# Two graph layers over a 4096-node adjacency matrix: which queues load the quarters of the matrix, how many buffers x has, and when the first tile's rows are loaded

## What was changed

Three things are altered. First, a quarter's four pieces are split from its fourth quarter on: SyncE (SP) issues two and ScalarE (ACT) issues two, where SP issued all four; ScalarE's issues stand in its program after `norm1` and after `high_h1T` of a tile. Second, x has four buffers in the prologue in place of two; SP loads the pairs 2 and 3 of x ahead of the first quarter, and the second and third quarter come after later pairs of x. Third, GpSimd loads the rows of the first tile pair before it stores the last two own parts, and waits for those two stores after that. Loops of ScalarE, SP and VectorE are written out for this, and ScalarE runs one square root of a constant at the start.

```diff
+XR = 4
-        xin = early(6, 0, 4 * D).rearrange("p (b d) -> p b d", b=2)
+        xin = [early(i, at, 2 * D) for i in (6, 14) for at in (0, 2 * D)]
...
+        def x_rows(eng, k):
+            for a in range(UN):
+                eng.dma_start(xin[k % XR][a * UP:(a + 1) * UP, :], x_v[a, k]).then_inc(x_in[k % XR], 16)
+        def adj_rows(eng, n, parts):
+            if n >= 3:
+                eng.wait_ge(bits_ready, n - 2)
+            for a in parts:
+                eng.dma_start(halves[n % 3][a * UP:(a + 1) * UP, :].rearrange("p (e c) -> p e c", e=2),
+                              adj_v[n // UN, n % UN, a]).then_inc(stage_in[n % 3], 16)
...
@@ SP @@
-            for n in range(3):
-                adj_rows(n)
-            with sp.Fori(0, NP2 - 1) as i:
-                for b in range(2):
-                    sp.wait_ge(h_ready, i * 2 + b + 1)
-                    for a in range(UN):
-                        sp.dma_start(xin[a * UP:(a + 1) * UP, b, :], ...).then_inc(x_in[b], 16)
+            x_rows(sp, 2)
+            x_rows(sp, 3)
+            adj_rows(sp, 0, range(UN))
+            for k in range(XR, NK):
+                sp.wait_ge(h_ready, k - XR + 1)
+                x_rows(sp, k)
+                if k in (XR, XR + 2):
+                    adj_rows(sp, (k - XR) // 2 + 1, range(UN))
             for n in range(3, 2 * NT):
-                adj_rows(n)
+                adj_rows(sp, n, range(UN // 2))
...
@@ GpSimd @@
-            with pool.Fori(0, NP2) as i:
+            with pool.Fori(0, NP2 - 1) as i:
                 for b in range(2):
-                    pool.wait_ge(own_ready, (i * 2 + b) * 2 + 2)
-                    pool.dma_start(own_d[...], ownA[:, b, :]).then_inc(own_out[b], 16)
-            for b in range(2):
-                pool.wait_ge(own_out[b], 16 * NP2)
+                    store_own(i * 2 + b, b)
...
+            for b in range(2):
+                pool.wait_ge(own_out[b], 16 * (NP2 - 1))
             row(0, 0)
             row(0, 1)
+            for b in range(2):
+                store_own(NK - 2 + b, b)
+            for b in range(2):
+                pool.wait_ge(own_out[b], 16 * NP2)
             store_x1(0, 0)
...
@@ ACT @@
+            x_rows(act, 0)
+            x_rows(act, 1)
             act.wait_ge(consts, 4)
+            nc.scalar.activation(std1[:, :], eps[:, :], ACT.Sqrt)
...
             highs(NK - 1, 1)
+            for n in range(3, 9):
+                adj_rows(act, n, range(UN // 2, UN))
...
+            for t in range(NT - 2):
+                norm1(t, t % 2)
+                if 2 * t + 9 < 2 * NT:
+                    adj_rows(act, 2 * t + 9, range(UN // 2, UN))
+                high_h1T(t, t % 2)
+                if 2 * t + 10 < 2 * NT:
+                    adj_rows(act, 2 * t + 10, range(UN // 2, UN))
+                copy_wh(t, t % 2, t // 2)
```

More of the change, by code:

```diff
@@ L206, in build @@
         wa_step = sem("wa_step")
-        x_in = [sem(f"x_in{i}") for i in range(2)]
+        x_in = [sem(f"x_in{i}") for i in range(XR)]
         dve_step = sem("dve_step")
@@ L319, in _ @@
                              .rearrange("p a d -> p (a d)")).then_inc(watt_in, 16)
-            def adj_rows(n):
-                if n >= 3:
-                    sp.wait_ge(bits_ready, n - 2)
-                for a in range(UN):
-                    sp.dma_start(halves[n % 3][a * UP:(a + 1) * UP, :].rearrange("p (e c) -> p e c", e=2),
-                                 adj_v[n // UN, n % UN, a]).then_inc(stage_in[n % 3], 16)
-            for n in range(3):
-                adj_rows(n)
-            with sp.Fori(0, NP2 - 1) as i:
-                for b in range(2):
-                    sp.wait_ge(h_ready, i * 2 + b + 1)
[L335 to L338, removed]
+            x_rows(sp, 2)
[6 more added lines that the diff above has]
+                    adj_rows(sp, (k - XR) // 2 + 1, range(UN))
             for n in range(3, 2 * NT):
-                adj_rows(n)
+                adj_rows(sp, n, range(UN // 2))
             sp.wait_ge(sr_ready, NJ)
@@ L432, in _, with store_own @@
             nc.gpsimd.tensor_copy(diag[:, :].rearrange("p (n e) -> p e n", e=2), diagf).then_inc(consts, 1)
-            with pool.Fori(0, NP2) as i:
+            def store_own(k, b):
+                pool.wait_ge(own_ready, k * 2 + 2)
+                pool.dma_start(own_d[bass.ds(k, 1)].rearrange("o p d -> p (o d)"), ownA[:, b, :]).then_inc(own_out[b], 16)
+            with pool.Fori(0, NP2 - 1) as i:
                 for b in range(2):
-                    pool.wait_ge(own_ready, (i * 2 + b) * 2 + 2)
-                    pool.dma_start(own_d[bass.ds(i * 2 + b, 1)].rearrange("o p d -> p (o d)"),
-                                   ownA[:, b, :]).then_inc(own_out[b], 16)
-            for b in range(2):
-                pool.wait_ge(own_out[b], 16 * NP2)
+                    store_own(i * 2 + b, b)
             def row(k, e):
@@ L646, in _ @@
         def _(act):
-            for b in range(2):
-                for a in range(UN):
-                    act.dma_start(xin[a * UP:(a + 1) * UP, b, :], x_v[a, b]).then_inc(x_in[b], 16)
+            x_rows(act, 0)
+            x_rows(act, 1)
             act.wait_ge(consts, 4)
+            nc.scalar.activation(std1[:, :], eps[:, :], ACT.Sqrt)
             def stds(k):
@@ L660, in norm @@
                 for e in range(2):
-                    last = nc.scalar.activation(h[:, b, e * D:(e + 1) * D], xin[:, b, e * D:(e + 1) * D], ACT.Relu,
+                    last = nc.scalar.activation(h[:, b, e * D:(e + 1) * D], xin[k % XR][:, e * D:(e + 1) * D], ACT.Relu,
                                                 bias=shift[:, e:e + 1], scale=rstd[:, e:e + 1])
@@ L689, in _ @@
             nc.scalar.activation(wext[:, 0, :, :], w_raw, ACT.Copy, scale=WSCALE).then_inc(ab_high, 1)
[L690 to L695, removed]
+            for k in range(2, NK):
+                stds(k)
+                highs(k - 2, k % 2)
+                norm(k, k % 2)
+                high_hT(k, k % 2)
             highs(NK - 2, 0)
             highs(NK - 1, 1)
+            for n in range(3, 9):
+                adj_rows(act, n, range(UN // 2, UN))
             def norm1(t, e):
@@ L702, in norm1 @@
                 act.wait_ge(norm1_ready, t + 1)
-                if not isinstance(t, int) or t >= 2:
+                if t >= 2:
                     act.wait_ge(h1T_ready, t - 1)
@@ L715, in copy_wh @@
                 act.wait_ge(wh_mm_ready, t + 1)
-                if not isinstance(k, int) or k:
+                if k:
                     act.wait_ge(wh_out[e], k * 16)
                 nc.scalar.activation(wh[:, e, :], ps_w[:, 0:D], ACT.Copy, scale=VSCALE / WSCALE).then_inc(wh_ready, 1)
-                nc.scalar.activation(sr[:, bass.ds(t, 1), :], ps_w[:, D:E1].unsqueeze(1), ACT.Copy,
+                nc.scalar.activation(sr[:, t:t + 1, :], ps_w[:, D:E1].unsqueeze(1), ACT.Copy,
                                      scale=1.0 / WSCALE).then_inc(sr_ready, 1)
[L722 to L737, removed]
+            for t in range(NT - 2):
[6 more added lines that the diff above has]
+                copy_wh(t, t % 2, t // 2)
             def signs(gr, q, some=4, rest=False):
@@ L782, in last_exps @@
                                      ACT.Exp).then_inc(exp_ready, 1)
-            high_h1T(NT - 3, 1)
-            copy_wh(NT - 3, 1, NK - 2)
             norm1(NT - 2, 0)
@@ L842, in _, with variances @@
             dve.sem_inc(mm_free, 4)
-            def variances(k, b, i):
-                dve.wait_ge(x_in[b], (i + 1) * 16 * UN)
+            def variances(k):
+                dve.wait_ge(x_in[k % XR], (k // XR + 1) * 16 * UN)
                 for e in range(2):
-                    last = nc.vector.bn_stats(stats[:, e, :], xin[:, b, e * D:(e + 1) * D])
+                    last = nc.vector.bn_stats(stats[:, e, :], xin[k % XR][:, e * D:(e + 1) * D])
                 last.then_inc(dve_step, 1)
@@ L882, in outputs @@
                                                    ALU.mult, ALU.subtract).then_inc(mm_free, 1)
-            variances(0, 0, 0)
+            variances(0)
             factors(0)
-            variances(1, 1, 0)
+            variances(1)
             factors(1)
@@ L923, in _, with pair @@
             dve.wait_ge(ab_ready, 4)
[L925 to L934, removed]
+            def pair(k):
+                variances(k)
+                low_hT(k - 1, 1 - k % 2)
+                factors(k)
+                outputs(k - 2, k % 2, k // 2 - 1)
+            for k in range(2, NK - 2):
+                pair(k)
             def to_bits(n):
@@ L1000, in _ @@
             turn(0)
-            two_pairs(NP2 - 2)
+            pair(NK - 2)
+            pair(NK - 1)
             low_hT(NK - 1, 1)
```

## The program it belongs to

```python
h = jnp.maximum(_layernorm(x, axis=-1), 0.0)
x = x + _L0_gnn_ref(h, adj, W_self, b_self, W_nb, b_nb, W_comb, b_comb)
h = jnp.maximum(_layernorm(x, axis=-1), 0.0)
x = x + _L1_gnn_ref(h, adj, W, a_l, a_r)

def _L0_gnn_ref(x, adj, ...):                 # mean over neighbours
    mask = (adj > 0).astype(x.dtype)
    deg = jnp.sum(mask, axis=1, keepdims=True)
    agg = mask @ x / jnp.maximum(deg, 1.0)
    combined = jnp.concatenate([x @ W_self + b_self, agg @ W_nb + b_nb], axis=-1)
    return jax.nn.relu(combined @ W_comb + b_comb)

def _L1_gnn_ref(H, A, ...):                   # attention over neighbours, 4 heads
    Wh = (H @ W).reshape(n, N_HEADS, D_K)
    sl = jnp.einsum('nhd,hd->nh', Wh, a_l)
    sr = jnp.einsum('nhd,hd->nh', Wh, a_r)
    e = leaky_relu(sl[:, :, None] + sr.T[None, :, :], negative_slope=0.2)
    e = jnp.where((A + jnp.eye(n) > 0)[:, None, :], e, -jnp.inf)
    alpha = softmax(e, axis=2)
    return jax.nn.elu(jnp.einsum('nhm,mhd->nhd', alpha, Wh).reshape(n, OUT_DIM))
```

## The kernel as it stood

| what | before |
| --- | --- |
| time, median of 3 runs (lowest to highest) | 927.12 us (921.49 to 929.98) |
| profiled execution: its own time, span of its trace | 926.83 us, 925.3 us |
| TensorE matmul / VectorE / ScalarE / GpSimd busy | 88% / 75% / 61% / 16% of the span |
| median from issue to landing of a 256 KB piece of the adjacency matrix (256 pieces) | 9.5 us |
| HBM read, written | 98.17 MB, 16.85 MB |

### Its profile

How to read it: one execution, slowest core, us unless ns; L and a number is a source line. 1 busy time by engine, 2 the same in 40 slices (tenths; PEclk the granted TensorE clock), 3 DMA queues, 4 the chain that set the end, 5 groups by cost and what they waited for, 6 DMA issues and landing times.

```text
span 925.3 us, 27005 instructions
## 1 busy us (share of the span) xinstructions
PE 810.1 (88%) x10789; PEld 730.2 (79%) x10789; DVE 697.0 (75%) x1339; ACT 563.1 (61%) x838; POOL 148.0 (16%) x253
## 2 busy tenths in 40 slices
PE   5697488888778788886999999999999999999995
PEld 3243476677667677775999999999999999999995
DVE  3588265555556556646888899988999889998884
ACT  3464021112112111216899999899998999989992
POOL 0011335333433345351000000000000000000000
PEclk9799879999999999997999999999999999999998
DMA  9446989999999999973104201141011221111011
GB/s 202 122 139 173 234 199 255 251 250 255 254 249 252 258 261 263 281 166 89 36 24 91 46 0 45 46 84 29 23 46 46 51 47 38 46 46 24 22 23 34
DMA packets 91104, 115.65 MB, mean 125 GB/s; under 512 B 62608, under 2 KB 64464, under 8 KB 91056
## 3 DMA queue, kind: packets, MB, share of 16 engines
q1 hardware_dynamic: 80096, 93.56, 42.1%
q0 software_dynamic: 9936, 20.86, 8.5%
q10 hardware_dynamic: 1024, 0.66, 0.3%
HBM read 98.17 MB, written 16.85 MB: 124 GB/s over the span
## 4 chain that ended last, share of the span: by engine, by line
PE 34%; DMA 26%; DVE 18%; ACT 10%; SPq 5%; issue 5%; DVEq 0%; POOL 0%; ACTq 0%; POOLq 0%
DMA stage<-in_adj 22%; ACT stage L749 7%; PE ps_x L613 7%; PE ps_a L613 7%; PE ps_t L613 7%; SPq L326 4%; PE ps_w L613 4%; PE ps_h L613 4%; DVE stage L1046 3%; DVE bits L941 3%; DMA mask<-in_x 2%; DVE stage L1036 2%; DVE stage L1056 2%; PE ps_t L561 1%; PE ps_t L563 1%
## 5 line engine op out<-in xcount | busy, mean ns | idle before, releaser
L561 PE MATMUL ps_t<-g,mask 128*128 128x257 f16 x1024 | 237.9, 280 | 2.9 <-DVE mask L948 2.9
L563 PE MATMUL ps_t<-g,mask 128*128 128x256 f16 x1024 | 237.4, 279 | 0.0
L749 ACT ACTIVATE stage<-rows,sr 128x1024 int8<-128x1024 f32 x192 | 204.1, 1168 | 5.7 <-PE ps_w L613 5.7
L749 ACT ACTIVATE stage<-bits,sr 128x1024 int8<-128x1024 f32 x192 | 204.3, 1168 | 2.5 <-PE ps_w L613 2.5
L1046 DVE SCALAR_TENSOR_TENSOR stage<-stage,mask 128x1024 int32<-128x1024 int32 x128 | 156.2, 1220 | 21.3 <-ACT stage L749 20.7
L613 PE MATMUL ps_x<-g,stage 128*128 128x130 f16 x2048 | 158.9, 220 | 9.6 <-DVE stage L1056 4.6
L613 PE MATMUL ps_t<-g,stage 128*128 128x130 f16 x2048 | 158.8, 219 | 0.0
L613 PE MATMUL ps_a<-g,stage 128*128 128x130 f16 x2048 | 158.4, 219 | 0.0
L941 DVE TENSOR_SCALAR bits<-stage 128x2048 uint8<-128x2048 int32 x64 | 78.9, 1232 | 100.2 <-DMA stage<-in_adj 100.0
L613 PEld LDWEIGHTS ps_x<-g,stage 128*128 128x128 fp8e4 x2048 | 127.5, 97 | 11.5 <-issue 11.4
L613 PEld LDWEIGHTS ps_t<-g,stage 128*128 128x128 fp8e4 x2048 | 127.7, 98 | 0.2
(11 more groups left out here) (129 smaller groups left out, 817.2 us busy)
## 6 DMA issues: line engine op xcount, KB each, us to landing
stage<-in_adj SPq DMA_DIRECT2D x256, 256.0 KB, 9.5
own_scratch<-mask POOLq DMA_DIRECT2D x16, 256.0 KB, 2.7
rows<-in_x POOLq DMA_DIRECT2D x128, 32.0 KB, 7.5
rows<-own_scratch POOLq DMA_DIRECT2D x32, 128.0 KB, 8.0
x_scratch<-late POOLq DMA_DIRECT2D x32, 128.0 KB, 7.7
bits<-s_scratch SPq DMA_DIRECT2D x8, 512.0 KB, 4.1
rows<-s_scratch SPq DMA_DIRECT2D x8, 512.0 KB, 4.9
late<-x_scratch SPq DMA_DIRECT2D x16, 256.0 KB, 3.2
```

Of the source, the lines that this page charges most:

```text
L561: nc.tensor.matmul(ps_t32[e][:, 0:D + 1], at, g[:, 2 * kk + b, D:2 * D + 1], start=kk + b == 0, stop=kk == NK - 1 and b == 1, skip_group_c ...
L563: last = nc.tensor.matmul(ps_t32[e][:, 0:D], at, g[:, 2 * kk + b, 0:D], start=False, stop=kk == NK - 1 and b == 1, skip_group_check=True)
L749: nc.scalar.activation(sign_bytes(sgn, k, b), srow[gr % 2], ACT.Sign, bias=sr[:, 2 * k + b, H + gr // NS:H + gr // NS + 1]).then_inc(act_s ...
```

## Timing with the edit

Change in run time: -5.3%.

The changed kernel took 872.91 us (median of 4 runs, 870.67 to 875.46) beside 924.31 us for the kernel before in the same comparison (median of 4 runs). The ratio is 0.9473, with a 95% interval of 0.9394 to 0.9552: about 49 us, or 5.3%, less. The profiled execution took 872.05 us, with a span of 870.5 us. In all that follows medians and ranges are of all executions, while ratios take only a kernel's faster ones (within 1.5% of its fastest), so the two differ where its times spread widely.

What follows compares the result with a forecast made beforehand. The prediction took DMA transfers to set the aggregation stage's pace. It summed 9.7 us from the prologue, 6.6 us from the first tile and nothing from the split to 16 us, 927 to 911 us, range 893 to 924 us.

Steps and rivals of the forecast that it cites:

- The direction: Whole kernel: faster by over 1%, chance 0.74; within 1%, 0.18; slower by over 1%, 0.08.
- what bounds the kernel: Aggregation stage: transfers set the pace, DMA share 1.04 at 255 GB/s; the attention stage only starts earlier or later.
- The prologue: Prologue: x pairs 2 and 3 loaded first remove 8.37 us TensorE idling and 1.3 us slow matmuls, 9.7 us.
- The first tile: First tile: rows loaded first take the own store off the chain; 43 us of transfers become 36.4, gaining 6.6 us.
- The split: Aggregation stage: a quarter over two queues adds no bytes or buffers, engines have no idle time; given nothing.
- The feared loss: Some 25 tiles: three queues hold up GpSimd's 8.89 us row loads; 37 us added, about 948 us; slower's chance 0.08.

## Looking back

### Why the prediction was right and wrong

The main cause of the outcome is that the split set the two queues on different halves of the partitions. A quarter comes in four pieces, each written to 32 partitions; in their old order the DMA engines wrote for two pieces on end to partitions 0-63 and then to 64-127. With SP on the lower and ScalarE on the upper half the matrix came at 240 GB/s where it had come at 202, and 4 KB took 223 ns of an engine in place of 271. That it is the halves, and not the second queue, was shown both ways. With two queues that both write to the lower half first and then to the upper the kernel took 905.4 us, 0.976 of the kernel before, where one queue in the old order took 0.978 (913.0 us, from 900.7 to 920.2), and the matrix came at 211 and 209 GB/s; with one queue that writes to the halves in turn it took 880.1 us, 0.951, beside 0.947 for the change itself. And when only the order of writing was changed in that one queue the ratio was 0.948, when only the order of reading was changed 0.973.

Forecast were 911 us, 893 to 924; it was 872.9. Point by point:

- *The direction, faster by over 1%, was right*, and would have been by the prologue and the first tile alone. So was what bounds the kernel: the attention stage only moved (519.7 us behind the last quarter before, 518.7 after), and the transfers set the pace of the aggregation stage.
- *The prologue, 9.7 us by loading two pairs of x ahead of the matrix, was about right*: the first quarter is turned to bits 8.0 us earlier. TensorE's idle time of 8.37 us was to go whole, and the six matmuls behind it were to fall from 2.74 to 1.47 us. In the changed kernel 3.13 and 1.63 us are left; VectorE, which TensorE waits for here, waited 7.3 us for x from 20 to 75 us before and, from 20 us to the first quarter, not at all after, so what is left is not a wait for x:

```profile
26.45 1.63 PE L540 MATMUL ps_a<-mask 128*128 128x512 f16 x6 [3.13 <-DVE mask L868]
```
- *The first tile, 6.6 us by loading its rows ahead of the last own stores, was about right*: VectorE's wait of 13.09 us for these rows is gone, and without the split the 21st quarter is turned to bits 14.5 us earlier than before, 8.3 of them from the prologue, which leaves some 6 (4 in a second kernel without the split). Prologue and first tile were put at 16 us; without the split the kernel was 13 us faster by the medians, 20 by the ratio of 0.9784.
- *The split, given nothing because it adds no bytes and no buffers and because the engines have no idle time there, was the step that failed.* It was worth 29 us by the ratios (0.9784 - 0.9473 = 0.0311 of 924.3 us), 38 by the medians. A DMA share of 1.04 was read as engines at their limit. The share counts the time that packets are under way, and that time itself was stretched: at the same share of 1.03 the changed kernel moves 300 GB/s in place of 257. The profile of before gave little warning: in its prologue the loads of x ran at 255 GB/s for a full share, the aggregation stage's traffic at 247. What would have told is which partitions the pieces under way were written to: two on end in the same half.
- *The feared loss, GpSimd's loads of rows held up by three queues (37 us over some 25 tiles), came about in its size but cost nothing on balance.* The waits of VectorE from 120 to 340 us, before and after (total us, times, longest):

```profile
DVE bits L941 <- DMA stage<-in_adj: 74.8, 36, 4.0
...
DVE late L970 <- DMA rows<-own_scratch: 1.0, 2, 0.8
```

```profile
DVE late L969 <- DMA rows<-own_scratch: 39.8, 25, 2.5
DVE bits L940 <- DMA stage<-in_adj: 12.3, 18, 1.5
```

The wait for rows grew from 1.0 to 39.8 us, 1.6 us in each of 25 tiles, but the wait for the matrix fell from 74.8 to 12.3 us, over more tiles in the same stretch. It is the new limit: these loads lead the chain that ended last with 14%. With one queue that writes to the halves in turn the rows are hardly waited for (1.5 us, once), and the matrix still is (54.3 us). The delay goes with the second queue: from issue to landing these loads took 9.3 us by the median in the changed kernel and 9.9 with both queues on one half at a time, but 7.2 to 8.0 in the kernel before and all with one queue. How the second queue delays them no run shows.

The Trainium skill has a rule for the main cause: "SBUF — State Buffer", section "Door 1: The DMA port swizzle", says that partitions 0-63 reach no more than the eight ports that 0-31 reach, and 64-127 the other eight, about 218 GB/s for eight. The runs agree: 202 to 211 GB/s for the matrix with one half at a time, 235 to 240 with both. They show that the halves matter; that ports are the reason no run shows by itself. The same page, in "Can I just issue two DMAs to hit both halves?", answers no, with a gain of 6% measured for two DMAs. Here, where pieces follow one another without a break, the measurement says otherwise: from 209 to 240 GB/s with the split, 15% more, and to 237 with one queue in another order.

### What to carry to other kernels

A DMA share near 1 says that packets are under way all the time, not that the engines move what they can: here a packet of 4 KB took from 223 to 271 ns at nearly the same share. Ask which partitions the pieces in flight are written to, and try another order. GB/s for a full share can be compared only between like transfers: in the prologue it was 255 for loads and 400 for stores. Where a load has to come in pieces of 32 or 64 partitions, order or share out the pieces so that both halves of the partitions are written at the same time; here that alone was worth 3 to 4% of the kernel, and the order of one queue gave nearly as much as a second one. When a stage gets faster, look for the next wait: here loads that had arrived just in time became the limit.

### What the runs showed of the hardware that had not been expected

- A second queue on the same DMA engines, with no more than that changed, moved the matrix at 211 GB/s where one queue moved it at 209.
- One queue that writes to the halves in turn reaches no steady rate: all traffic ran at 322 GB/s from 200 to 270 us and at 288 from 270 to 340. Two queues on one half at a time, at 264 GB/s from 130 to 340 us, had a stretch of 305 from 261 to 287 us. That the engines fall in and out of step with each other is a guess that was not tested.
- The kernel with one queue and one half at a time spread over 20 us (900.65 to 920.18 in 10 runs), the one with one queue and the halves in turn over 18 (873.60 to 891.81 in 4), the changed kernel over 5 (870.67 to 875.46 in 4).
